# Two shared feed-forward groups of a two-layer gated cross-attention kernel, moved and re-staffed

### What does this kernel compute?

```python
x = x + tanh(g_xattn[0]) * xattn0(layernorm(x), ctx, mask)
x = x + tanh(g_ffn[0])   * ffn0(layernorm(x))
x = x + tanh(g_xattn[1]) * xattn1(layernorm(x), ctx)
x = x + tanh(g_ffn[1])   * ffn1(layernorm(x))
# ffn: shared = (silu(x @ ws1) * (x @ ws3)) @ ws2          for every token
#      routed = gate * (silu(xe @ w1[e]) * (xe @ w3[e])) @ w2[e]   for its experts
#      out = shared + sum of routed
```

### What was edited?

Three things are done.

First, layer one's fourth shared group moves behind its routed tiles, as layer two's has been. Its chunk 0 stands ahead of the last tile's multiply back; the other chunks follow it, and the constants of layer two are turned after it. ScalarE does only the silus; the products and the four results are done by VectorE, inside the first three steps of layer two's attention (`late_shared`): chunks 0 and 1 ahead of the first `a.y` addition, chunk 2 in the next step, chunks 3 to 5 and the results in the third. TensorE begins layer two's attention when all results are read.

Second, as the shared expert's weights and middles now stay in `work` through the routed stage, the routed buffers of layer one move: gathered and turned tokens into `layer_constants`, the silu (into which the product is now written in place), turned middles and results into the parts of `xn_turned` that groups 0 to 2 no longer need. The raw `w1` and `w2` and the buffers `a.y` move into `expert_weights`; so SP loads `w1` and `w2` only when the last routed tile is done (before: at 257 us). Context tiles 0 to 2 are loaded when the late group's last up is done, tiles 3 to 7 when its multiply back is done; `kv_slot` is reordered to fit.

Third, layer two's late group: its chunk 0 needs no wait for the last scatter's copy, VectorE multiplies straight from PSUM in place of ScalarE's copy and GpSimd's product, `m.fin` has eight buffers, and the additions run in pairs of tiles, so that two independent additions stand between dependent ones; four products are put among them. The results come last, and the last four stores wait for them.

```diff
-        self.early = NB // GT - n
+        self.early = NB // GT - 1
...
-                tmp = Arena((xnT_t, 0, KD * NB * T))
+                tmp = Arena((W, used1 + 4096, WCOLS))
...
+                m.gT = Arena((KT, 1216, 1792)).take(2, KD, P)
+                done = (NB // GT - 1) * GN
+                rar = Arena((xnT_t, 0, done))
+                m.midT, m.yo = rar.take(l.FC, P), rar.take(2, D)
+                m.silu = Arena((xnT_t, NB * T, NB * T + done)).take(l.F)
+                m.mid = m.silu
...
                     for b in range(YR):
                         y_load(b)
+                    sp.wait_ge(m.up_done.sem, m.up_done.at(NB // GT * (LAYERS[0].FC - 1)))
+                    for b in range(3):
+                        ctx_load(l, b)
+                    sp.wait_ge(m.late_done.sem, m.late_done.at(GT))
                     for b in range(3, KV1):
                         ctx_load(l, b)
...
                     b = A[1]
+                    sp.wait_ge(m.rout_done.sem, m.rout_done.at(l.tiles))
                     sp.dma_start(b.w1_r, ...)
                     sp.dma_start(b.w2_r, ...)
-                sp.wait_ge(m.gturn_done.sem, m.gturn_done.at(l.tiles - 2))
-                if l.n == 0:
-                    for b in range(3):
-                        ctx_load(LAYERS[1], b)
...
+            for j in range(FR):
+                fin_load(j)
+            for j in range(GT * l.early):
+                fin_load(j + FR)
                 sp.wait_ge(m.fin_ready.sem, m.fin_ready.at(j + 1))
+                store(sp, j)
+            for j in range(GT * l.early, NB):
+                sp.wait_ge(m.shared_read.sem, m.shared_read.at(j + 1))
+                store(sp, j)
...
+                    if i == l.tiles and l.n == 0:
+                        routed_read(l)
+                        chunk(l, NB // GT - 1, 0)
...
             for l in LAYERS:
                 setup(l)
+                if l.n:
+                    pe.wait_ge(B[0].shared_read.sem, B[0].shared_read.at(NB))
                 attention(l)
                 shared(l)
                 routed(l)
-            shared_late(LAYERS[1])
+                shared_late(l)
...
+                def late_shared(i):
+                    for c in ((0, 1), (2,), (3, 4, 5))[i - FIRST] if i - FIRST < 3 else ():
+                        middle(LAYERS[0], NB // GT - 1, c)
+                    if i == FIRST + 2:
+                        results(LAYERS[0], NB // GT - 1)
...
+            for j in range(0, NB, 2):
+                if j in (0, 2, 6, 12):
+                    middle(l, NB // GT - 1, (0, 2, 6, 12).index(j))
+                for b in (j, j + 1):
...
+                    v_.scalar_tensor_tensor(tile_of(xs, b), m.fin[0:T, b % FR, 0], ...)
+                for b in (j, j + 1):
...
+                    v_.scalar_tensor_tensor(tile_of(xs, b), m.fin[0:T, b % FR, 1], ...)
+            dve.wait_ge(m.fin_ready.sem, m.fin_ready.at(NB))
             results(l, NB // GT - 1)
...
-            for c in range(LAYERS[1].FC):
-                middle(LAYERS[1], NB // GT - 1, c, 2 * LAYERS[1].FC)
```

More of the change, by code:

```diff
@@ L117, in kv_slot @@
 def kv_slot(l, b):
-    return b % 4 if l.n == 0 else (4, 6, 7, 5, 0, 1, 2, 3)[b % KV1]
+    return b % 4 if l.n == 0 else (2, 3, 4, 0, 1, 5, 6, 7)[b % KV1]
 def read_order(l):
@@ L374, in flamingo @@
                 m.g = [g4[:, u] for u in range(4)]
-            m.gT = rar.take(2, KD, P)
-            m.silu = rar.take(l.F)
-            m.mid = rar.take(l.F)
-            m.midT = rar.take(l.FC, P)
-            m.yo = rar.take(2, D)
+                m.gT = rar.take(2, KD, P)
+                m.silu = rar.take(l.F)
+                m.mid = rar.take(l.F)
+                m.midT = rar.take(l.FC, P)
+                m.yo = rar.take(2, D)
+            m.late_done = one_layer("f", "late_done", l)
             m.weights_in = one_layer("f", "weights_in", l)
@@ L400, in flamingo @@
             else:
-                m.fin_in0 = one_layer("f", "fin_in0", l)
-                m.fin_in1 = one_layer("f", "fin_in1", l)
-                m.fin_in2 = one_layer("f", "fin_in2", l)
-                m.fin_in3 = one_layer("f", "fin_in3", l)
+                m.fin_in = [one_layer("f", f"fin_in{u}", l) for u in range(FR)]
                 m.fin_ready = one_layer("f", "fin_ready", l)
@@ L868, in _ @@
             routed(LAYERS[0])
+            shared(LAYERS[0], late=True)
             act.wait_ge(B[0].rout_done.sem, B[0].rout_done.at(LAYERS[0].tiles))
@@ L1175, in shared, with routed_read @@
                         last = (g, c)
+            def routed_read(l):
+                m = B[l.n]
+                pe.wait_ge(m.rsilu_ready.sem, m.rsilu_ready.at(l.tiles * l.halves))
+                pe.wait_ge(m.rmid_ready.sem, m.rmid_ready.at(l.tiles * l.halves))
             def shared_late(l):
                 a, m = A[l.n], B[l.n]
-                pe.wait_ge(m.rsilu_ready.sem, m.rsilu_ready.at(l.tiles * l.halves))
-                pe.wait_ge(m.rmid_ready.sem, m.rmid_ready.at(l.tiles * l.halves))
+                g = NB // GT - 1
+                if l.n == 1:
+                    routed_read(l)
+                    chunk(l, g, 0)
                 pe.wait_ge(m.gT_ready.sem, m.gT_ready.at(l.tiles))
                 pe.wait_ge(m.midT_a.sem, m.midT_a.at(l.tiles))
-                pe.wait_ge(m.y_ready.sem, m.y_ready.at(l.tiles))
-                g = NB // GT - 1
+                if l.n == 0:
+                    pe.wait_ge(m.midT_d.sem, m.midT_d.at(l.tiles))
                 for c in range(l.FC):
-                    chunk(l, g, c)
+                    if c:
+                        chunk(l, g, c)
+                    if c == 1:
+                        pe.wait_ge(m.y_ready.sem, m.y_ready.at(l.tiles))
                     if c:
@@ L1500, in results, with middle @@
                 tanh_f = tanh_g[0:T, 2 + l.n:3 + l.n]
-                dve.wait_ge(m.shared_done.sem, m.shared_done.at(g + 1))
+                if g < l.early:
+                    dve.wait_ge(m.shared_done.sem, m.shared_done.at(g + 1))
                 for j in (read_order(l) if g == l.early - 1 else range(GT)):
                     xt = tile_of(xs, g * GT + j)
+                    if g >= l.early:
+                        dve.wait_ge(m.late_done.sem, m.late_done.at(j + 1))
                     v_.scalar_tensor_tensor(xt, ps[0:T, 4 + j, 0:D], tanh_f, xt, ALU.mult, ALU.add
                                             ).then_inc(m.shared_read.sem, 1)
+            def middle(l, g, c):
+                m = B[l.n]
+                n = g * l.FC + c
+                r = l.rows(c)
+                dve.wait_ge(m.silu_ready.sem, m.silu_ready.at(n + 1))
+                if (g, c) == (2, 0):
+                    dve.wait_ge(m.shared_done.sem, m.shared_done.at(2))
+                if not l.half(c):
+                    dve.wait_ge(m.up_done.sem, m.up_done.at(ups(l, g, c)))
+                up = ps[r:2 * r, c % 2, 0:GN] if l.half(c) else ps[0:r, 2 + c % 2, 0:GN]
+                v_.tensor_tensor(m.midT_s[0:r, c], m.silu_s[c % 2][0:r], up, ALU.mult
+                                 ).then_inc(m.mid_ready.sem, 1)
             def dispatch(l):
```

88 lines of the change are left out of this document (31 added, 57 removed).

### What did one profiled run look like?

One profiled execution on the slowest core, in us unless ns is written; L12 is line 12 of the kernel. 1 busy time (PEld: TensorE's weight loads), 2 busy tenths in 40 slices (PEclk: granted clock), 3 DMA queues, 4 the chain that ended last, 5 costly groups with the idle time before them and its releaser, 6 DMA issues.

```text
span 869.1 us, 12839 instructions
## 1 busy us (share of the span) xinstructions
PE 824.1 (95%) x3892; PEld 585.1 (67%) x3892; DVE 378.2 (44%) x1367; ACT 292.6 (34%) x693; POOL 174.9 (20%) x202
## 2 busy tenths in 40 slices
PE   6999999999999999999959999999999999999995
PEld 5787786666667676677647888765656666666653
DVE  4799988432222222222266666569122112211227
ACT  2777774320112222121124555541022222222220
POOL 4111102221001212121121111021113333333221
PEclk9799999999999999999979999999999999999998
DMA  7466569003010010112065473400001111111127
GB/s 193 124 188 195 176 201 357 7 1 124 1 43 25 30 32 31 31 33 76 19 177 187 154 271 117 142 23 1 19 25 49 48 43 43 49 49 43 37 67 211
DMA packets 49707, 79.13 MB, mean 91 GB/s; under 512 B 6278, under 2 KB 32396, under 8 KB 49644
## 3 DMA queue, kind: packets, MB, share of 16 engines
q1 hardware_dynamic: 25936, 37.91, 14.7%
q10 hardware_dynamic: 17804, 24.91, 8.5%
q0 software_dynamic: 5904, 15.50, 5.9%
HBM read 65.43 MB, written 12.87 MB: 90 GB/s over the span
## 4 chain that ended last, share of the span: by engine, by line
PE 73%; DVE 6%; issue 2%; DMA 2%; ACT 1%; SPq 0%; DVEq 0%; POOLq 0%; ACTq 0%
PE ps L1230 25%; PE ps L1249 14%; PE ps L1152 6%; PE ps L1123 6%; PE ps L1260 4%; PE ps L957 2%; PE ps L1077 2%; PE ps L1009 2%; PE ps L1038 2%; PE ps L1044 2%; PE ps L1206 1%; PE ps L1000 1%; PE ps L1108 1%; DMA work<-returned 1%; PE ps L987 1%
## 5 line engine op out<-in xcount | busy, mean ns | idle before, releaser
L1230 PE MATMUL ps<-expert_weights,work 128*128 x616 | 229.2, 521 | 0.7 <-issue 0.7
L1230 PEld LDWEIGHTS ps<-expert_weights,work 128*128 128x128 f32 x616 | 112.9, 191 | 82.4 <-issue 51.3
L1249 PE MATMUL ps<-expert_weights,work 128*128 x532 | 128.3, 384 | 1.6 <-ACT work L860 1.6
L1249 PEld LDWEIGHTS ps<-expert_weights,work 128*128 128x128 f32 x532 | 99.4, 190 | 39.1 <-issue 25.3
L1893 POOL DMA_INDIRECT returned<-work,ints x56 | 55.2, 986 | 281.7 <-PE ps L1206 229.2
L860 ACT COPY work<-ps 128x512 f32<-128x512 f32 x56 | 32.8, 585 | 215.4 <-PE ps L1260 215.4
L1751 DVE TENSOR_TENSOR work<-work,ps 128x512 f32<-128x512 f32 x35 | 24.1, 688 | 132.2 <-PE ps L1230 132.2
L1840 POOL TENSOR_TENSOR x_stream<-x_stream,layer_constants 112x256 f32<-112x256 f32 x32 | 25.6, 800 | 179.2 <-DVE expert_weights L1415 169.8
L1748 DVE SCALAR_TENSOR_TENSOR work<-ps,work 128x352 f32<-128x352 f32 x42 | 24.5, 583 | 85.1 <-ACT work L852 67.4
L1736 DVE COPY work<-ps 128x256 f32<-128x256 f32 x56 | 23.8, 424 | 82.2 <-PE ps L1249 82.2
L1884 POOL DMA_INDIRECT work<-xn_rows,ints x41 | 39.9, 972 | 87.5 <-PE ps L1206 39.5
(11 more groups left out here) (303 smaller groups left out, 1276.9 us busy)
## 6 DMA issues: line engine op xcount, KB each, us to landing
expert_weights<-in_L_ffn_W_dram ACTq DMA_DIRECT2D x24, 512.0 KB, 4.7
work<-in_ctx_dram SPq DMA_DIRECT2D x32, 336.0 KB
expert_weights<-in_L_ffn_w_eDF_dram ACTq DMA_DIRECT2D x8, 704.0 KB, 5.0
expert_weights<-in_L_ffn_w_eDF_dram SPq DMA_DIRECT2D x8, 704.0 KB, 8.8
xn_rows<-expert_weights ACTq DMA_DIRECT2D x32, 112.0 KB, 2.7
work<-returned SPq DMA_DIRECT2D x16, 224.0 KB, 3.3
expert_weights<-mask_rows SPq DMA_DIRECT2D x16, 164.1 KB, 3.6
expert_weights<-in_L_ffn_w_eFD_dram ACTq DMA_DIRECT2D x4, 640.0 KB, 7.0
```

The source lines that it names most:

```text
L1230: ins = mm(ps[:, 2 * half + h, 0:l.FH], m.gT[:, u % 2, k], w.rearrange("p a f -> p (a f)"), start=(k == 0), stop=(k == KD - 1))
L1249: ins = mm(ps[:, 7, 0:D], m.midT[0:r, c], w, start=(c == 0), stop=(c == l.FC - 1))
```

### How fast was the old version?

| | us |
|---|---|
| median of three runs | 872.93 |
| lowest and highest run | 871.53, 872.99 |
| the profiled execution, whole | 870.8 |
| its span, first to last instruction | 869.1 |

### What happened to the run time?

The edit saved 1.6% of the run time.

| | before | after |
|---|---|---|
| median, us | 872.96 (4 runs, 871.53 to 874.4) | 859.41 (4 runs, 858.14 to 860.13) |
| the profiled execution, whole | 870.8 | 860.13 |
| its span | 869.1 | 858.4 |

The ratio is 0.9837, with a 95% interval of 0.9823 to 0.9851: 13.55 us less. The forecast was 12.9 less.

A forecast was written before the change was run, and what follows sets the result against it. TensorE, busy 95% of the span, was taken as the bound, with gains only where it waits or is done: 8.76 us at the change of layers plus 4.1 at the end, 12.9 off 872.93, gives 860.1 us; range 855.5 to 865.0.

The forecast's parts named there:

- Part 1: Layer one's group 3 taken out ahead of the routed tiles: the routed stage starts 27.27 us earlier, otherwise unchanged.
- rival (d): Layer one's routed tiles: shared buffers stop silus and products running beside PE, 23.7 us slower, 883.7 us; chance 0.07.
- Part 2: Group put back behind layer one's routed tiles: attention of layer two begins at 435.40 instead of 444.16, 8.76 us gained.
- cover: Late group of layer one: VectorE's product 2 is done 3.7 us before PE wants it for its multiply back.
- The bounds of 0 to 3.5: Change of layers: us by which the w1 and w2 loads slow the scatter and y loads; nothing taken on the path.
- Rival (c): Layer one's late group waits for the scatter's chain, delay 6.4 us, 2.7 beyond the cover: 863.8 us; chance 0.09.
- The clock: Change of layers: PE's clock falls after 1.65 us of idle time, so none of a possible 1.77 us is won.
- Rival (a): The clock holds through the change of layers: 1.77 us more, 10.53 gained there, 858.3 us; chance 0.28.
- rival (e): Attention's start: the wait moves behind late results, constants and context, and the end gains nothing: about 872 us; chance 0.04.
- Part 3: The end, layer two's late group: independent additions on VectorE and eight buffers gain 4.1 us, between 2.5 and 5.
- The data bound: The end: 5.5 MB of loads and stores at 266 GB/s take 20.7 us, so the end comes at 864 to 865.
- Rival (b): The end is bound by data and SP, nothing gained there beyond the noise: 864.2 us; chance 0.10.

The follow-up runs named there:

- changed kernel once more: The changed kernel measured again with no edit: median 857.34 us, ratio 0.9819.
- the loads behind: The changed kernel with the loads of w1 and w2 asked for behind the y loads: median 857.10 us, ratio 0.9819.
- the last two kernels: The changed kernel with constants turned early and the end's additions reordered, 853.45 us; the same with w1 and w2 behind the y loads, 856.04 us.
- The hold of 32 copies: The changed kernel with VectorE held by 32 dependent copies before layer two's first addition: median 865.42 us, ratio 0.9909.
- the six compared above: Changed kernel twice (859.41, 857.34 us); with four end buffers (864.23), the old end (864.44), w1/w2 behind y loads (857.10), VectorE held by 16 copies (857.88).
- the end alone: The kernel before with only the changed end, layer one's fourth group left ahead of its routed tiles: median 868.91 us, ratio 0.9947.
- the two comparisons of medians: The changed kernel against the kernel before, first measured at 859.41 us (ratio 0.9837), then again without an edit at 857.34 us (0.9819).

### Why was the prediction right, by its steps?

**Part 1** held: from group 2's last chunk to the late group's first, 402.46 - 219.05 = 183.41 us in the changed kernel once more; before, from group 3's last chunk to the same point, 429.83 - 246.41 = 183.42. So the routed stage is the same to a hundredth, and rival (d), slower routed tiles, falls.

**Part 2**: 8.47 measured for 8.76. The late group took 0.34 us more than summed: the second chunk 3.20 for 3.01, the last two multiplies back 3.63 for 3.46. Its cover was sized too large: the scatter's chain took 7.90 us instead of the 6.26 that I had carried over from before, so 2.45 us are left of 3.7. The bounds of 0 to 3.5 for the slowing of the scatter held it: it landed in 4.6 us instead of 2.4, and only 1.0 of these 2.2 comes from `w1` and `w2` (4.6 against 3.6 with the loads behind; the last two kernels have 4.7 and 3.2). What the rest comes from is open. I had taken 0 on the path, which is right, because the cover was enough. Rival (c) falls: it needed a chain that comes another 2.45 us later than it did, and PE has no wait there. The hold of 32 copies shows what it would have looked like. The Trainium skill, page "DMA: Bandwidth & Descriptors", section "Queues, rings and completion order", has a DMA engine take turns between its queues. This trace does not decide it: the loads, asked for at 410.87 and 411.29, had landed by about 414.5 (3.6 and 2.7 us), and the scatter of 411.99 landed after them, at 416.6.

**The clock** is the step that failed. I took a fall after 1.65 us of idle time because one of 1.75 us had one. Rival (a) had no fall, and its sign, a clock of 1.00 through attention's first steps, stands in the first two profiles of the changed kernel. Neither is a property of the kernel: it is one in some executions and the other in others. In the six compared above the gain of about 1.6 us comes in both, since the execution with a fall here has none in layer two's shared stage. So with the clock the change of layers is worth 10.03 us (rival (e), the wait that only moves, falls with it), and rival (a)'s sum of 10.53 is nearer to it than the forecast's 8.76. The Trainium skill, page "TensorE: Matmul & The Clock Gate", section "HAM oscillation — how this bites in real kernels", warns of idle gaps longer than these. Behind 1.71 us the clock fell all the same in four of seven profiles, as in the earlier trace rows behind 1.75.

**Part 3**: 4.01 us (3.68 in the first profile) for 4.1, from errors that cancel; that it came so close is luck. VectorE's own sum was 4.4. The second tile was costed at 0.6 us of lateness and held VectorE for 1.48 (1.72 in the first profile): its load, asked for right behind the first, took 4.48 us (4.62) where the earlier trace rows have 3.3. The last result is followed by 2.5 us to the end of the span instead of 2.3. Against that, the pairs cost less than the 0.41 per addition that I took, 1.58 / 4 = 0.40, and products 0.53 each instead of 0.62. The data bound, worked out at 266 GB/s, was no bound: the DMA engines gave 343 GB/s at 845 to 852 with their share at 1.06. Why they gave 266 at a share of 0.90 in the earlier trace rows was not tested; as a limit it was wrong. Rival (b) rested on it and fell with the end alone.

**The sum**: 8.76 + 4.1 = 12.9 forecast; 8.47 + 1.56 + 4.01 = 14.0 in profiles with the same start; 13.55 and 15.97 in the two comparisons of medians. The forecast is low by the clock. That the first comparison lies within 0.7 us of it is partly luck, since three of its four executions seem to have had the late start.

### What carries over to other kernels?

A wait between two layers that hangs on a chain of transfers can be covered by independent work of the engine that waits, and the check to make first is who else on the covering path stands behind the chain: here VectorE's products did, with 2.45 us left. A better order of the additions is worth nothing while the loads' landing time (here 4.5 to 4.8 us) exceeds what the consumer needs for the tiles in the ring, two pairs of 1.58 us with four buffers: these lost all of the end's gain and more. What eight buffers are worth with the old order was not run; in the profile of before VectorE waited for loads for only 0.42 + 0.52 + 0.50 us after the first. Before explaining two or three microseconds between two profiles, compare a stage that was not touched: here the start alone made 2.4 to 6 us.

### What did the runs show of the hardware?

- At the kernel's start the same four products took 1.10 or 2.03 us, by how long PE's clock stayed at its lower level; that alone moved all later stages by 2.43 us, and by 6.0 in one execution, with the granted clock's column at 1.00.
- A pause of PE of 1.71 us was followed by a fall of the clock in four of seven executions, one of 3.3, 4.9, 4.34 or 7.35 us in each that had it. A fall cost 1.65 us in attention's first steps, 1.69 in the shared stage's first chunk behind its pause of 1.76, and 3.07 behind the pause of 4.34 in the late group.
- A scatter beside 768 KB of loads on another queue landed in 4.6 to 4.8 us, with these loads behind it in 3.6 and 3.2.
- Of several loads of 224 KB asked for one right behind the other, the one that VectorE waited for at the end's start landed 4.48 to 4.89 us after its issue, with four buffers (4.84) as with eight.
